# A two-layer attention network on one core: the causal mask of the single-head maxima moves from TensorE to VectorE

## The edit

128 units of layer 0 that hold one head lose both mask products. Their score matmul then closes the bank and signals VectorE. VectorE reads the bank, adds a mask of float32 from SBUF, writes the sum back to the bank and takes the running maximum of it in one instruction. GpSimd makes that mask at the start: zeros, and -1e30 above the diagonal in the last 128 columns; VectorE waits for it once. Units with two heads and all of ScalarE's tiles keep their mask products.

```diff
--- before.py
+++ after.py
@@ -89,6 +89,11 @@
 def heads_of(fill):
     kind, slot, k = fill
     return tiles_of(slot)[k] if kind == "E" else units_of(slot)[k][1]
+
+
+def masked_by_vector(fill):
+
+    return fill[0] == "M" and layer_of(fill[1]) == 0 and len(heads_of(fill)) == 1
 
 
 def half_of(fill):
@@ -272,6 +277,7 @@
         above, below = sb("above", [P, 3 * HALF], BF16), sb("below", [P, 3 * HALF], BF16)
         mask_qk, mask_kq = sb("mask_qk", [P, P], BF16), sb("mask_kq", [P, P], BF16)
         pick = sb("pick", [P, 3 * HALF], BF16)
+        causal = sb("causal", [P, TOKENS])
         minus_ones = sb("minus_ones", [2, TOKENS], BF16)
         minus_half = sb("minus_half", [P, BLOCKS])
         one = sb("one", [1, 1])
@@ -686,6 +692,9 @@
                 for dst, src in first_rows("k", h, part):
                     pool.dma_start(dst, src).then_inc(first_loaded[("k", h)], 16)
 
+            then_wait(pool.memset(causal[:], 0.0))
+            pool.affine_select(out=causal[:, TOKENS - P:TOKENS], in_=causal[:, TOKENS - P:TOKENS], pattern=[[-1, P]],
+                               compare_op=ALU.is_ge, fill=MASKED, base=0, channel_multiplier=1).then_inc(consts_ready, 1)
             inverse_std("q", 1)
             for h in range(2):
                 for part in range(3):
@@ -840,7 +849,8 @@
                 pair, lo = pair_of(group, js[k] // 2), HALF * (js[k] % 2)
                 return pe.matmul(bank_of(("M", slot, u))[:, k * width:(k + 1) * width],
                                  q_stack[n][lo:lo + MAX_ROW, pair, qb * P:(qb + 1) * P],
-                                 k_stack[n][lo:lo + MAX_ROW, pair, 0:width], start=True, stop=(l == 1))
+                                 k_stack[n][lo:lo + MAX_ROW, pair, 0:width], start=True,
+                                 stop=(l == 1 or masked_by_vector(("M", slot, u))))
 
             def mask(fill, k, narrow):
 
@@ -866,11 +876,11 @@
                         if k < len(heads_of(f)):
                             kind, slot, at = f
                             last = (score_tile if kind == "E" else score_unit)(slot, at, k)
-                            if layer_of(slot) == 1:
+                            if layer_of(slot) == 1 or masked_by_vector(f):
                                 last.then_inc(act_full if kind == "E" else dve_full, 1)
                     for narrow in (False, True):
                         for f in pair:
-                            if layer_of(f[1]) == 0 and k < len(heads_of(f)):
+                            if layer_of(f[1]) == 0 and k < len(heads_of(f)) and not masked_by_vector(f):
                                 last = mask(f, k, narrow)
                                 if narrow and k == len(heads_of(f)) - 1:
                                     last.then_inc(act_full if f[0] == "E" else dve_full, 1)
@@ -997,7 +1007,11 @@
                 else:
                     to = to[:, js[0] % 2, js[0] // 2, qb:qb + 1]
                 dve.wait_ge(dve_full, DVE_AT[use] + 1)
-                dve.tensor_reduce(to, scores, AX_X, ALU.max).then_inc(dve_read, 1)
+                if masked_by_vector(use):
+                    dve.tensor_tensor_reduce(scores, scores, causal[:, TOKENS - width:TOKENS], 1.0, MASKED,
+                                             ALU.add, ALU.max, to).then_inc(dve_read, 1)
+                else:
+                    dve.tensor_reduce(to, scores, AX_X, ALU.max).then_inc(dve_read, 1)
 
             def split_max(group):
 
@@ -1170,6 +1184,7 @@
                                       ).then_inc(low_ready[(0, t)], 1)
             dve.wait_ge(w_loaded[2], 16 * 4)
             dve.tensor_reduce(absmax[:], raw_int4[:], AX_X, ALU.max, apply_absolute_value=True).then_inc(absmax_ready, 1)
+            dve.wait_ge(consts_ready, 8)
             for s in range(LEAD):
                 for u in range(len(units_of(s))):
                     reduce_unit(s, u)
```

## What the kernel has to compute

```python
# layer 0, attention
q_lat = einsum('bqhd,hdl->bhql', q, k_eff)
attn = einsum('bhql,bkl->bhqk', q_lat, c_kv) / sqrt(hs)
attn = where(tril(ones((T, T))), attn, -inf)
attn = softmax(attn, axis=-1)
y_lat = einsum('bhqk,bkl->bhql', attn, c_kv)
y = einsum('bhql,hld->bqhd', y_lat, v_eff)
x = x + y
x = x + int4_linear(layernorm(x)) + low_rank(layernorm(x))
# layer 1, attention without a mask
x = x + circulant(softmax(Q @ K.T * scale) @ V)
# layer 1, feed-forward: squared ReLU, projection, five spiking steps
x = x + mean_of_spikes(relu(layernorm(x) @ W_fc.T) ** 2 @ W_proj.T)
```

## Where the time went without the edit

| | |
|---|---|
| median of 3 runs | 507.95 us (506.64 to 508.94) |
| profiled execution, its own time | 505.88 us |
| span of its trace | 504.1 us |
| TensorE (PE) busy | 416.2 us, 83% |
| TensorE weight loads (PEld) busy | 175.3 us, 35% |
| VectorE (DVE) busy | 362.0 us, 72% |
| ScalarE (ACT) busy | 292.5 us, 58% |
| GpSimd (POOL) busy | 199.4 us, 40% |
| TensorE, share of the chain that ended last | 51% |
| VectorE, share of that chain | 27% |

### Profiler output for the unedited kernel

How to read it: one execution, slowest core, us unless ns; L and a number is a source line. 1 busy time by engine, 2 the same in 40 slices (tenths; PEclk the granted TensorE clock), 3 DMA queues, 4 the chain that set the end, 5 groups by cost and what they waited for, 6 DMA issues and landing times.

```text
span 504.1 us, 9627 instructions
## 1 busy us (share of the span) xinstructions
PE 416.2 (83%) x3624; PEld 175.3 (35%) x3624; DVE 362.0 (72%) x782; ACT 292.5 (58%) x614; POOL 199.4 (40%) x269
## 2 busy tenths in 40 slices
PE   5554989898978898999898899889998899988461
PEld 3221545445534331234445242222323122232230
DVE  6453686688667989966744889998985989662252
ACT  3401566656845677787564457768687556866110
POOL 5694021843475374027522483226421402033031
PEclk9955699999989999999888699999999889999595
DMA  3278011341063005203220024200410000000000
GB/s 92 70 112 114 12 27 41 77 72 27 3 100 50 3 19 91 42 2 64 35 33 2 1 56 61 33 3 14 83 28 5 2 23 2 1 2 21 0 1 21
DMA packets 22555, 18.22 MB, mean 36 GB/s; under 512 B 6874, under 2 KB 20652, under 8 KB 22508
## 3 DMA queue, kind: packets, MB, share of 16 engines
q1 hardware_dynamic: 17132, 10.48, 11.4%
q0 software_dynamic: 5376, 7.11, 8.1%
HBM read 3.59 MB, written 1.05 MB: 9 GB/s over the span
## 4 chain that ended last, share of the span: by engine, by line
PE 51%; DVE 27%; ACT 7%; DMA 4%; POOL 4%; issue 3%; SPq 1%; POOLq 0%; DVEq 0%; ACTq 0%
DVE row_max L1000 19%; PE heads_bank L905 14%; PE bank_dve L841 10%; PE bank_act L819 5%; ACT probs L1207 4%; PE bank_act L749 3%; PE bank_act L785 3%; DMA q_stack<-max_rows 3%; PE bank_dve L718 3%; PE bank_dve L860 2%; PE bank_act L713 2%; PE bank_act L771 2%; PE bank_dve L888 2%; POOL k_stack L687 1%; PE bank_act L860 1%
## 5 line engine op out<-in xcount | busy, mean ns | idle before, releaser
L1000 DVE TENSOR_REDUCE row_max<-bank_dve 128x1 f32<-128x512 f32 (+2 forms) x448 | 267.7, 646 | 73.2 <-PE bank_dve L860 47.3
L1207 ACT ACTIVATE probs<-bank_act 128x512 f32<-128x512 f32 (+1 forms) x448 | 225.2, 575 | 106.2 <-PE bank_act L860 61.8
L841 PE MATMUL bank_dve<-k_stack,q_stack 48*128 48x512 bf16 (+3 forms) x512 | 158.9, 364 | 30.7 <-DVE row_max L1000 17.9
L819 PE MATMUL bank_act<-q_stack,k_stack 50*128 50x512 bf16 (+3 forms) x512 | 137.8, 357 | 11.7 <-DMA q_stack<-max_rows 10.3
L905 PE MATMUL heads_bank<-probs,v_ones 128*18 128x512 f32 (+3 forms) x1024 | 121.4, 545 | 0.2 <-ACT probs L1207 0.2
L841 PEld LDWEIGHTS bank_dve<-k_stack,q_stack 48*128 48x128 bf16 x512 | 44.5, 96 | 170.2 <-DVE row_max L1000 132.0
L860 PE MATMUL bank_act<-mask_kq,pick 64*128 64x128 bf16 (+1 forms) x512 | 54.1, 211 | 0.0
L860 PE MATMUL bank_dve<-mask_qk,pick 64*128 64x64 bf16 (+1 forms) x512 | 53.9, 217 | 0.0
L819 PEld LDWEIGHTS bank_act<-q_stack,k_stack 50*128 50x128 bf16 x512 | 38.0, 95 | 30.5 <-issue 10.8
L593 POOL DMA_DIRECT2D k_stack<-parts_k x84 | 47.1, 568 | 1.9 <-POOL parts_k L626 1.9
L860 PEld LDWEIGHTS bank_act<-mask_kq,pick 64*128 64x128 bf16 x512 | 40.8, 99 | 8.2 <-issue 2.7
(11 more groups left out here) (190 smaller groups left out, 442.0 us busy)
## 6 DMA issues: line engine op xcount, KB each, us to landing
k_stack<-parts_k POOLq DMA_DIRECT2D x84, 64.0 KB, 3.6
q_stack<-parts_q SPq DMA_DIRECT2D x72, 64.0 KB
x_normed<-in_L_attn_x_dram SPq DMA_DIRECT2D x4, 256.0 KB, 3.2
x_added<-in_L_attn_x_dram SPq DMA_DIRECT2D x4, 256.0 KB, 4.8
q_stack<-max_rows SPq DMA_DIRECT2D x64, 4.0 KB
out_dram<-result SPq DMA_DIRECT2D x4, 256.0 KB, 2.3
q_stack<-parts_q SPq DMA_DIRECT2D x24, 32.0 KB
k_stack<-parts_k POOLq DMA_DIRECT2D x24, 32.0 KB, 3.3
```

The source lines that it names most:

```text
L819: return pe.matmul(bank_of(("E", slot, t))[:, k * width:(k + 1) * width], k_stack[n][lo:lo + ROWS, pair, kb * P:(kb + 1) * P], q_stack[n][ ...
L841: return pe.matmul(bank_of(("M", slot, u))[:, k * width:(k + 1) * width], q_stack[n][lo:lo + MAX_ROW, pair, qb * P:(qb + 1) * P], k_stack[ ...
L1000: dve.tensor_reduce(to, scores, AX_X, ALU.max).then_inc(dve_read, 1)
L1207: act.activation(probs[slot % P_RING][:, begin:begin + len(js) * width], act_bank(use)[:, 0:len(js) * width], ACT.Exp).then_inc(act_read, 1)
```

## Timing with the edit

Run time went up by 0.86%.

Over 20 executions of each kernel on the same chip, the change takes 510.36 us (507.24 to 514.63) and the kernel before 506.31 us (502.43 to 510.99). The ratio is 1.0086, with a 95% interval from 1.0062 to 1.0110, so some 4 us are lost. The profiled execution took 510.05 us. Each ratio compares with executions of the kernel before in the same session.

What follows compares the result with a forecast made beforehand. In layer 0 TensorE and VectorE were taken to limit each other. 4 us off by missing mask products and 3 on by VectorE's fused step nearly cancel, giving 507.0 us, range 500 to 516.

Steps and rivals of the forecast that it cites:

- TensorE's gain, 4 us: Layer 0: taking away 256 mask products saves about 6 us over 16 groups, 4 of them on the path.
- VectorE's time, 10 us more: Layer 0, 128 units: fused step 8 to 10 ns more, writing the maximum about 80 ns, 10 us in all.
- What comes through of it, 3 to 4 us: Of VectorE's added time 3 to 4 us come through, above all in slots with four single-head units in a row.
- The mask and its setup on GpSimd should fit into its waits.: GpSimd's building of the mask at the start fits into its waits, with nothing added to the time.
- The strongest way to the other side: Layer 0: fused step 150 to 200 ns longer, 19 to 26 us of VectorE time, half on path, 516 us.

Runs made afterwards that it cites:

- the last kernel: The change with GpSimd held until the split and the last third of batch 2's k_stack load moved from slot 17.6 to 21: median 506.53 us.

## Review

### Why the prediction was wrong

The forecast was 507.0 us, 1 us under the 507.95 us of the kernel before's first three executions, so nearly no change: 4 us gained on TensorE, 3 us lost on VectorE, nothing for the mask itself. The time, 510.36 us, lies in the range of 500 to 516, but the kernel became slower by 0.86% (0.62 to 1.10). Four kernels separate the terms. All of them build the mask; they differ in whether TensorE's mask products of the 128 units are there, and in whether VectorE takes the plain maximum or the fused step (addition and maximum in one). Median and ratio to before:

| | mask products kept | mask products away |
|---|---|---|
| plain maximum | 509.60 us, 1.0060 (1.0020 to 1.0101) | 505.23 us, 0.9986 (0.9953 to 1.0019) |
| fused step | 510.53 us, 1.0094 (1.0057 to 1.0131) | 510.36 us, 1.0086 (1.0062 to 1.0110), the change |

- **TensorE's gain, 4 us.** Right in size with the plain maximum: the missing products are worth 0.7%, nearly 4 us. With the fused step in place, as in the change, they are worth 0.1%, which is nothing that can be told from noise. The forecast added gain and loss as if neither touched the other. The four intervals are too wide to be sure of this difference. In the traces the gain is partly paid back at once: four of the five kernels without the products have a wait of 1.8 to 1.9 us for the transfer of a group's row maxima between 103 and 106 us and 3.4 to 6.8 us at half clock around its end or up to 1.4 us behind it, the fifth has another wait of 1.7 us in its place and 10.2 us at half clock from 102.2 us on, and none of the five with the products has either.
- **VectorE's time, 10 us more.** Too high. The fused instruction (706 ns for 512 columns against 684, 585 for 384 against 551) and the 141 ns read that follows it overlap with their neighbours, and VectorE was busy only 6.1 us longer, 48 ns per unit where about 90 were forecast. The terms themselves were off the other way: 22 and 34 ns where 8 to 10 were forecast for the step, and 141 for the read where the forecast had 80, a guess that no run had shown. The forecast's own terms add up to about 11 us and not 10.
- **What comes through of it, 3 to 4 us, spread over the slots with four single-head units.** The forecast's size lies between two measured ones: the fused step costs 1.0%, about 5 us, with the products away, and 0.3% with them kept. A part of it is spread: TensorE's score matmuls between 60 and 275 us wait 7.7 to 8.2 us for row maxima in the five traces with the fused step and 6.1 to 7.1 in the five with the plain maximum. The forecast missed the other part, one stall at 122 us. TensorE waits there for two VectorE instructions on 16 columns, a CAST and a subtraction, that split the maxima of a group into two bf16 parts. The maxima are ready later, and in all three traces with the fused step and no change to GpSimd's order, the CAST starts 0.04 us behind a GpSimd instruction, where it starts 0.09 us ahead of it in all five traces with the plain maximum. That CAST then takes 1.03 us instead of 0.17, and TensorE waits 1.81 us instead of 0.72. With GpSimd made to wait there until the split is done, the change took 506.02 us, 1.0004 of before (0.9967 to 1.0040). **The main cause of the loss is the fused step: with the plain maximum in its place the same kernel is at 0.9986 and not at 1.0086. The way by which its cost reached TensorE in all three traces is the longer stall at 122 us.** How much of the 5 us goes by it isn't settled. The slots around it, 26 to 28, took 7.7 to 8.9 us with the fused step, 5.6 to 7.1 with the plain maximum and 4.5 with GpSimd held back, so the cure also removes time that the fused step didn't cost. GpSimd wasn't held back in a kernel with the plain maximum.
- **"The mask and its setup on GpSimd should fit into its waits."** This step failed, by 2 to 3 us that the sum put at nothing. The two instructions do stand in GpSimd's idle time (0.53 and 0.29 us), yet a kernel that only builds the mask is 1.0060 of before (1.0020 to 1.0101), and 1.0039 (1.0008 to 1.0069) with the building 4 us earlier; the tile without the building is 0.9968 (0.9932 to 1.0004). TensorE's first wait for a transfer of row maxima is 7.3 to 8.9 us in all eight kernels that build the mask, and 6.9 and 6.3 us in the two that don't; how one leads to the other is open.
- **The strongest way to the other side** was 150 to 200 ns more per fused step, half of 19 to 26 us on the path. The instructions' durations do add up to 163 to 175 ns more, but VectorE's busy time grew by 48 ns per unit, and the loss was 4 us.

Why VectorE's two small instructions are long beside GpSimd's stands in no trace. What the traces show is when: a CAST of 16 columns took 0.17 us when it started 0.09 us ahead of GpSimd's instruction and 1.03 us when it started 0.04 us behind.

### What to carry to other kernels

When an edit makes one link of a handover 0.1 us longer, look in the trace for what starts within that margin: here 0.13 us of shift beside a GpSimd instruction of 1.04 us turned a CAST of 0.17 us on the path into one of 1.03 us, a cliff and not a slope. Let the small one go first with a wait on GpSimd's side, which here cost GpSimd 0.66 us of idle time and gave 4 us back. Test each half of a change by itself and in both states of the other half: the missing products were worth 4 us beside the plain maximum and nothing measurable beside the fused step. Test the constants that it needs too: the helper that looked free cost 2 to 3 us. And compare a stretch with several traces before its length is put down to the edit: the kernel before had the shortest of five with the plain maximum.

### What the runs showed of the hardware

- One VectorE instruction that adds and takes the running maximum appears as two: 706 ns for 128x512 float32 with one input in PSUM, and a 141 ns read, whose start is 0.59 to 0.65 us behind the main one's. In a row three such pairs took as long as three plain maxima, 1.90 us, and two took 1.24 us against 1.18.
- Beside a GpSimd elementwise instruction of 1.04 to 1.27 us and started behind it, VectorE's CAST on 128x16 took up to 1.03 us (the change, 122.18 us) and its TENSOR_TENSOR up to 1.31 (the last kernel, 101.24 us; 1.19 in the change, 123.25 us). With GpSimd held back they took 0.17 and 0.18 us, at 121.12 and 121.33 us. Beside GpSimd's DMA issues of 0.56 us each, with no other GpSimd instruction running, the same TENSOR_TENSOR took 1.17 us in the kernel before at 99.15 us and 0.17 in the change at 99.50; why isn't known.
- A start 0.04 us behind GpSimd's in three traces of three and 0.09 us ahead of it in five of five is no play of chance, although whole executions of one kernel differ by 7 us.
- With 0.8 us of GpSimd's work added in the first 10 us, the wait for the first row-maxima transfer, near 49 us, was 0.4 to 2.6 us longer, with no known way between them.
- Around the wait at 121 us TensorE's granted clock fell to 0.50 in seven of eight traces, starting between 1.0 us before and 0.6 us after the matmul that ended the wait: for 3.4 us in four of the five with a wait of 0.72 us, and for 3.4, 3.4 and 6.8 us in the three with one of 1.81 us. In the two traces without this wait it stayed at 1.00.
